# Mixture-of-experts routing in a graph-network kernel: one comparison for the one-hots of both ranks, other matmuls for the positions, two sums on another engine

### What is the reference?

```python
probs_full = jax.nn.softmax(jnp.einsum('th,eh->te', x, router_w), axis=-1)   # [1250, 64]
probs, idx = jax.lax.top_k(probs_full, 2)
flat_e, flat_p = idx.reshape(-1), probs.reshape(-1)
order = jnp.argsort(flat_e, stable=True)
...
pos = arange(N) - offsets[flat_e[order]]     # place of each choice in its expert's queue
keep = pos < 512
gate = where(keep, flat_p[order], 0.0)
out[tok] += (gelu(x @ w1.T + b1) @ w2.T + b2) * gate
```

### What does the change do?

`choose` makes both ranks' one-hots of both tiles with one comparison of 256 columns and adds them with a second instruction. `positions` reads the ranks' one-hots and needs only the first of the two; it has five matmuls as before, three of them now 128 columns wide. The constant 1/(SF·SW) is applied to the probabilities instead of the gate. The sums for the third and fourth pair are made on POOL.

```diff
         @block.gpsimd
             inv_std_2(TILES - 2)
             inv_std_2(TILES - 1)
+            for j in range(PAIRS - 3, PAIRS - 1):
+                pool.wait_ge(pos_made, j + 1)
+                pool.wait_ge(chosen_done, j + 1)
+                chain(pool.tensor_tensor(chosen_sum[:, :], chosen_sum[:, :], chosen[:, 0, :], ALU.add))
+                pool.tensor_tensor(chosen_sum[:, :], chosen_sum[:, :], chosen[:, 1, :], ALU.add).then_inc(sum_done, 1)
...
             def positions(j):
-                pe.wait_ge(chosen_done, j + 1)
                 if j >= 1:
                     pe.wait_ge(sum_done, j)
                     pe.wait_ge(gate_done, j)
-                for u in range(2):
-                    to = p_P[0:ROWS, EXPERTS * u:EXPERTS * (u + 1)]
-                    pe.matmul(to, ones[:, :], chosen_sum[:, :], start=True, stop=False)
-                    if u == 1:
-                        pe.matmul(to, ones[:, :], chosen[:, 0, :], start=False, stop=False)
-                    ins = pe.matmul(to, earlier[:, :], chosen[:, u, :], start=False, stop=True)
+                pe.matmul(p_P[0:ROWS, 0:2 * EXPERTS], ones[:, :],
+                          chosen_sum[:, :].unsqueeze(1).broadcast_to([ROWS, 2, EXPERTS]), start=True, stop=False)
+                pe.wait_ge(ranked_done, j + 1)
+                for rank in range(2):
+                    pe.matmul(p_P[0:ROWS, EXPERTS:2 * EXPERTS], ones[:, :], ranked[:, rank, 0, :], start=False, stop=False)
+                for rank in range(2):
+                    ins = pe.matmul(p_P[0:ROWS, 0:2 * EXPERTS], earlier[:, :],
+                                    ranked[:, rank, :, :].rearrange("p u e -> p (u e)"), start=False, stop=(rank == 1))
                 ins.then_inc(pos_made, 1)
...
             def choose(j):
                 dve.wait_ge(best_done, j + 1)
-                chain(dve.tensor_copy(best_f[:, :, :], best_at[:, :, :]))
+                chain(dve.tensor_copy(best_h[:, :, :], best_at[:, :, :]))
                 if j >= 1:
                     dve.wait_ge(sum_done, j)
-                ts(first_hot[:, 0, :], iota[0:ROWS, 0:EXPERTS], best_f[:, 0, 0:1], None, ALU.is_equal)
-                chain(ts(first_hot[:, 1, :], iota[0:ROWS, 0:EXPERTS], best_f[:, 1, 0:1], None, ALU.is_equal))
-                for u in range(2):
-                    ins = stt(chosen[:, u, :], iota[0:ROWS, 0:EXPERTS], best_f[:, u, 1:2], first_hot[:, u, :],
-                              ALU.is_equal, ALU.add)
-                ins.then_inc(chosen_done, 1)
+                shape = [ROWS, 2, 2, EXPERTS]
+                dve.tensor_tensor(ranked[:, :, :, :], iota[0:ROWS, 0:EXPERTS].unsqueeze(1).unsqueeze(1).broadcast_to(shape),
+                                  best_h[:, :, 0:2].rearrange("p u r -> p r u").unsqueeze(3).broadcast_to(shape),
+                                  ALU.is_equal).then_inc(ranked_done, 1)
+                dve.wait_ge(ranked_done, j + 1)
+                dve.tensor_tensor(chosen[:, :, :], ranked[:, 0, :, :], ranked[:, 1, :, :], ALU.add).then_inc(chosen_done, 1)
 
             def chosen_probs(j):
                 dve.wait_ge(chosen_done, j + 1)
-                dve.tensor_tensor(chosen_p[:, :, :], probs[:, :, :], chosen[:, :, :], ALU.mult).then_inc(chosen_p_done, 1)
+                stt(chosen_p[:, :, :], probs[:, :, :], 1.0 / (SF * SW), chosen[:, :, :], ALU.mult, ALU.mult)\
+                    .then_inc(chosen_p_done, 1)
 
             def gates(j):
...
-                                                   op1=ALU.mult, accum_out=gate[:, u, :])
-                chain(ins)
-                ts(gate_s[:, :, :], gate[:, :, :], 1.0 / (SF * SW), None, ALU.mult).then_inc(gate_done, 1)
+                                                   op1=ALU.mult, accum_out=gate_s[:, u, :])
+                ins.then_inc(gate_done, 1)
...
             result(TILES - 5)
-            sum_chosen(PAIRS - 3)
             xT_low(TILES - 1)
...
             best_two(PAIRS - 1)
-            sum_chosen(PAIRS - 2)
             choose(PAIRS - 1)
             chosen_probs(PAIRS - 1)
             gates(PAIRS - 1)
```

More of the change, by code:

```diff
@@ L201, in gnn_ffn @@
         best_at = sb("best_at", [ROWS, 2, 8], u32)
-        best_f = sb("best_f", [ROWS, 2, 8])
-        first_hot = sb("first_hot", [ROWS, 2, EXPERTS], f16)
+        best_h = sb("best_h", [ROWS, 2, 8], f16)
+        ranked = sb("ranked", [ROWS, 2, 2, EXPERTS], f16)
         chosen = sb("chosen", [ROWS, 2, EXPERTS], f16)
         chosen_sum = sb("chosen_sum", [ROWS, EXPERTS], f16)
-        gate = sb("gate", [ROWS, 2, 1])
         gate_s = sb("gate_s", [ROWS, 2, 1])
@@ L249, in gnn_ffn @@
         probs_done, best_done, chosen_p_done = sem("probs_done"), sem("best_done"), sem("chosen_p_done")
-        chosen_done, sum_done, pos_made, gate_done = sem("chosen_done"), sem("sum_done"), sem("pos_made"), sem("gate_done")
+        ranked_done, chosen_done, sum_done, pos_made, gate_done = sem("ranked_done"), sem("chosen_done"), sem("sum_done"), sem("pos_made"), sem("gate_done")
         hid_hi_done = sem("hid_hi_done")
```

### What did one profiled run look like?

One profiled execution on the slowest core, in us unless ns is written; L12 is line 12 of the kernel. 1 busy time (PEld: TensorE's weight loads), 2 busy tenths in 40 slices (PEclk: granted clock), 3 DMA queues, 4 the chain that ended last, 5 costly groups with the idle time before them and its releaser, 6 DMA issues.

```text
span 179.5 us, 3363 instructions
## 1 busy us (share of the span) xinstructions
PE 167.3 (93%) x1184; PEld 119.5 (67%) x1184; DVE 147.6 (82%) x366; ACT 88.0 (49%) x176; POOL 61.7 (34%) x99
## 2 busy tenths in 40 slices
PE   5999899999999999999999998999999999979960
PEld 3666577777777776765766667776867676847830
DVE  3689899999998989699667848975897789988882
ACT  3682466657546565532013433831774186585800
POOL 6491447836538270390014231111211130440000
PEclk9999999999999999999999999999999999999995
DMA  5967992264685565775100000000100110203033
GB/s 145 318 235 147 356 320 61 54 124 86 113 167 125 101 111 97 147 143 96 54 0 0 4 0 0 0 4 0 59 0 4 57 59 0 61 20 96 20 98 114
DMA packets 21564, 16.13 MB, mean 90 GB/s; under 512 B 15383, under 2 KB 16145, under 8 KB 21546
## 3 DMA queue, kind: packets, MB, share of 16 engines
q1 hardware_dynamic: 21342, 15.66, 35.2%
q0 software_dynamic: 96, 0.23, 0.4%
q10 hardware_dynamic: 108, 0.01, 0.0%
HBM read 10.02 MB, written 5.86 MB: 89 GB/s over the span
## 4 chain that ended last, share of the span: by engine, by line
PE 61%; DVE 18%; POOL 8%; ACT 5%; issue 5%; DVEq 1%; POOLq 0%; ACTq 0%
PE p_A L615 7%; PE p_A L556 5%; PE p_S L592 4%; PE p_S L596 4%; PE p_S L593 4%; PE p_G L592 4%; PE p_G L596 4%; PE p_G L593 4%; POOL rstd L385 3%; DVE wn_raw L840 3%; PE p_G L715 3%; PE p_S L715 2%; PE p_G L716 2%; PE p_S L716 2%; ACT wn_hi L486 2%
## 5 line engine op out<-in xcount | busy, mean ns | idle before, releaser
L384 POOL TENSOR_SCALAR ve<-squares 125x1 f32<-125x1 f32 x20 | 5.2, 260 | 60.7 <-ACT wn_hi L486 42.4
L929 DVE TENSOR_TENSOR hot_row<-places,key_col 128x960 f16<-128x960 f16 (+1 forms) x28 | 20.7, 738 | 3.8 <-PE p_A L615 3.8
L715 PE MATMUL p_G<-g_hi,adj 125*125 125x512 f16 x50 | 19.1, 381 | 0.0
L715 PE MATMUL p_S<-g_hi,adj 125*125 125x512 f16 x50 | 19.0, 380 | 0.0
L716 PE MATMUL p_G<-g_lo,adj 125*125 125x512 f16 x50 | 18.9, 379 | 0.0
L716 PE MATMUL p_S<-g_lo,adj 125*125 125x512 f16 x50 | 18.9, 379 | 0.0
L929 DVE TENSOR_TENSOR hot_col<-places,key_col 128x1008 f16<-128x1008 f16 (+1 forms) x28 | 18.6, 663 | 0.0
L486 ACT ACTIVATE wn_hi<-wn_raw,neg_mean 125x512 f32<-125x512 f32 x10 | 7.2, 720 | 22.8 <-DVE neg_mean L837 22.8
L372 POOL TENSOR_TENSOR x_all<-x_all,bet 125x512 f32<-125x512 f32 x10 | 15.5, 1560 | 8.3 <-DVE hot_col L929 8.3
L615 PEld LDWEIGHTS p_A<-hot_col,hot_row 128*120 128x120 f16 x220 | 14.6, 133 | 2.3
L458 ACT ACTIVATE s_all<-p_S 125x512 f32<-125x512 f32 x10 | 6.0, 597 | 19.8 <-PE p_S L597 18.9
(11 more groups left out here) (178 smaller groups left out, 432.8 us busy)
## 6 DMA issues: line engine op xcount, KB each, us to landing
counts<-count_stage SPq DMA_DIRECT2D x27, 117.2 KB, 4.3
adj<-counts SPq DMA_DIRECT2D x10, 312.5 KB, 4.7
x_all<-in_x SPq DMA_DIRECT2D x10, 256.0 KB, 6.9
result<-s_all SPq DMA_DIRECT2D x10, 224.0 KB
wn_raw<-in_w_neigh_t SPq DMA_DIRECT2D x4, 256.0 KB, 4.5
ws_raw<-in_w_self_t SPq DMA_DIRECT2D x4, 256.0 KB, 5.8
w_raw<-in_w_t SPq DMA_DIRECT2D x2, 512.0 KB, 7.7
result<-s_all SPq DMA_DIRECT2D x10, 26.0 KB
```

What stands on the lines that cost most here:

```text
L715: pe.matmul(p_N[i % 2][0:ROWS, :], adj[:, b, src_tile], g_hi[:, b, :], start=(b == 0), stop=False)
L929: ins = dve.tensor_tensor(hot[:, q, 0:chunks, :].rearrange("p c (r t) -> p c r t", t=2), places[:, 0:n].rearrange("p (r t) -> p r t", t=2) ...
```

### How fast was the old version?

| what | value |
|---|---|
| median of 3 runs | 181.01 us (181.0 to 181.78) |
| the profiled execution's own time | 181.31 us |
| its span | 179.5 us |
| PE busy | 167.3 us, 93% of the span |
| DVE busy | 147.6 us, 82% |
| ACT busy | 88.0 us, 49% |
| POOL busy | 61.7 us, 34% |
| DVE comparison of 960 columns, f16, with a broadcast operand (L929), 28 of them | mean 738 ns |
| DVE multiplication by `chosen`, 128 columns f32 (L1145) | mean 286 ns |
| the two sums of `chosen`, 64 columns f16 (L1160, L1161) | mean 181 and 192 ns |
| PE matmul of 64 columns in `positions` (L768) | mean 223 ns from start to end, a new one every 60 to 70 ns |

### What was expected?

PE was taken to bound the middle, and a chain of waits mostly through DVE the time after about 145 us. Gains of 0.9, 0.4 and 0.2 us, less 0.2 on PE, gave 1.3 us: 179.7 us, range 178.9 to 180.7.

### Faster or slower?

Change in run time: -0.6%.

| | before | changed |
|---|---|---|
| median | 181.00 us (180.85 to 181.78, 6 runs) | 180.05 us (179.80 to 180.35, 6 runs) |
| ratio, 95% interval | | 0.994 [0.9924, 0.9957] |
| the profiled execution's own time | 181.31 us | 179.80 us |
| its span | 179.5 us | 178.0 us |

What follows compares the result with a forecast made beforehand.

Steps and rivals of the forecast that it cites:

- the last pair: End of the kernel: sums leaving DVE, earlier gates and no gate scaling together win 0.9 us.
- the way from the comparison to the gates: Last pair: gates start about 1.1 us after the comparison starts instead of 1.55, 0.4 us won.
- VectorE's time saved in the middle: Middle of the kernel: PE is busy throughout each 10 us stretch, so DVE time saved there is worth nothing.
- the sums that leave VectorE: Last pair: the two sums of chosen move from DVE to POOL, about 0.3 us won.
- 0.2 for the scaling: Last pair: the separate scaling of the gate is gone, 0.2 us with its wait.
- The comparison was put at 0.40 us: In choose, the new 256-column comparison on DVE takes 0.40 us, bounds 0.30 and 0.45.
- The scaling further up: Gate scaling on the chain at 159.31 and 168.34 us, before the last pair: leaving it out wins 0.4 us.
- the third pair's choose, near 147 us: Third pair on DVE: the new choose wins 0.2 us.
- The 0.2 us for wider matmuls: Positions on PE: three of five matmuls go from 64 to 128 columns, costing at most 0.06 us per pair.
- POOL has nothing else to do by then and finishes them in time: Last pair: POOL is free to make the sums of chosen taken from DVE, about 0.3 us there.
- the 181.9 us: Whole kernel, strongest opposing case: slow broadcast comparison, POOL's sums slowing DVE, wider matmuls pushing PE; no gain at the end.
- The milder case: Whole kernel: only part of the gain survives, as other waits take over; no size given.

### Why was the prediction right, and what it mis-sized?

The prediction was 179.7 us (178.9 to 180.7), faster; the kernel took 180.05 us, down from 181.00. What makes it faster is the last pair of tiles, which nothing else covers, where the way from the comparison to the gates fell from 1.55 to 1.05 us, together with one scaling instruction of 0.2 us that stood on the critical chain behind several gates. With the old choose and positions put back alone the kernel took 180.57 us, with the scaling put back alone 180.55 us: each is worth about half a microsecond. That VectorE's time saved in the middle is worth nothing held: the changed kernel's lead over the one before was 0.30 us at 13 us and 0.29 us at 142 us.

- The last pair was forecast to win 0.9 us: 0.3 for the sums that leave VectorE, 0.4 from the comparison to the gates, 0.2 for the scaling. The traces show 0.20, 0.49 and 0.21, so 0.90. The sums were mis-sized: they took 0.31 us on VectorE, but the cast behind them has to wait for `best_at` to finish when nothing stands between, and 0.1 us of them had run in that time. In the whole kernel this gain doesn't show: with both late sums put back on VectorE it took 179.82 us, no more than the changed kernel, as the stop told of below was 0.16 us in that trace and not 0.36. With that stop padded away in both, the sums on VectorE cost 0.19 us by the traces (medians 180.22 and 179.77 us, intervals overlapping). The way from comparison to gates was mis-sized the other way: 1.05 us, where 1.1 was forecast.
- The comparison was put at 0.40 us, within 0.30 and 0.45. It took 0.425. The Trainium skill ("VectorE: DVE Perf Modes", The TRN2 errata) has (N + 151) / 0.96 ns for an fp32 tensor_tensor; for 256 columns at one a cycle an estimate from it is 424 ns, though these are f16, and for the addition of 128 f16 columns, taken at two a cycle, 224 ns. The trace agrees with both, 425 and 225 ns. The Trainium skill ("VectorE: DVE Perf Modes", What auto-detection actually checks) wants 16-bit tensors with step 1 for the doubled rate, and the comparison's second input repeats one element. The trace agrees, though no run tested it apart: another comparison of the kernel before (L929) lays its repeated operand out in pairs of adjacent elements, and takes 408 ns for 480 columns, less than the new one for 256:

```profile
L929 DVE TENSOR_TENSOR hot_row<-places,key_col 128x480 f16<-128x480 f16 x1 | 0.4, 408 | 1.3 <-PE p_A L615 1.3
```

  The forecast's lower bound of 0.30 us was drawn from that line's comparisons of 960 columns (27 of them at 750 ns; 738 is the mean with the one of 480), and so from the faster kind. Its upper bound was given as 0.45 us, but its working, 292 ns and 128 more columns at one per cycle, comes to 425 ns, which is what was measured.
- The scaling further up was forecast at two places, near 159 and 168 us, for 0.4 us. It gave 0.21 us at the first; at the second the lead fell by 0.16 us, as VectorE stood still there (below). A third place, near 142 us, was left out of the sum, as the chain was taken to run through VectorE only from 145 us on; it gave 0.20 us.
- The step that failed is "the third pair's choose, near 147 us, gives 0.2 us". It gave none and lost 0.04 us. The instruction behind it waits for GpSimd's `rstd`, which took 0.71 us beside the new comparison and 0.55 us beside the old ones. With only choose and positions put back it started at 147.75 us without a wait, in the changed kernel at 147.83 us after a wait of 0.18 us. The Trainium skill ("SBUF — State Buffer", Who interferes with whom) says that a VectorE instruction with two SBUF inputs contends with a GpSimd instruction that reads SBUF. The trace agrees: the new comparison has two such inputs and was running when `rstd` began, the old first one (L837) has a single one and a scalar. The old second one (L840) has two as well, but started 0.31 us after `rstd`, which took 0.55 us all the same; so what counted here was what VectorE was doing as `rstd` began. Timeline of POOL, then of DVE, in the kernel before:

```profile
147.56 0.55 POOL L385 TENSOR_TENSOR rstd<-ve,minus_half 125x1 f32<-125x1 f32 x1
```

```profile
147.87 0.48 DVE L840 SCALAR_TENSOR_TENSOR chosen<-iota,best_f,first_hot 125x64 f16<-125x64 f16 x2
```

- The 0.2 us for wider matmuls was a cost that never came. `positions` held PE for 0.26 us before and 0.29 us now, near 118 us, and PE was level again after the next product. The chain of before, then of the changed kernel:

```profile
118.23 0.03 PE p_P L765
118.26 0.06 PE p_P L768
118.32 0.06 PE p_P L765
118.37 0.06 PE p_P L767
118.43 0.06 PE p_P L768
118.49 1.32 PE p_A L556 x6
```

```profile
117.94 0.06 PE p_P L767
117.99 0.09 PE p_P L771 x2
118.08 0.14 PE p_P L773 x2
118.23 1.30 PE p_A L561 x6
```

- That "POOL has nothing else to do by then and finishes them in time" held: its sums for the fourth pair were done at 167.98 us, 3.9 us ahead of the comparison that needs them. Nor did they hold VectorE up there: started 1.8 us later, counted from the start of `positions`, they left its 0.47 us of idle time before the seventh tile's result as it was. In that kernel they did slow one later instruction (`neg_top`) by 0.10 us.
- Not foreseen was that VectorE would stand still for 0.47 us (0.36 more than elsewhere) before the seventh tile's result. Delaying GpSimd's sums left the stop unchanged; 21 one-element memsets at VectorE's start, which only shift its stream of instructions, removed it and moved a packet of instructions on queue 14 from 168.8 to 162.8 us. By the traces of the two kernels the stop costs 0.14 us at the end.

So the forecast 1.3 us were 1.1 us in the traces and 0.95 us in the medians. What is lacking is the third pair's choose (0.2 forecast, about 0.05 lost) and the fourth pair's scaling with the stop (0.2 forecast, 0.16 lost); the place near 142 us (0.2) and the matmuls (0.2) came in for most of it. The range held, but partly by luck, as errors of opposite sign met. Of what could have gone against the forecast, the comparison running well beyond its bound, GpSimd's sums slowing VectorE and PE pushed by wider matmuls did not come about in the changed kernel; the 181.9 us given for them is not added up from terms (without the gain at the end the forecast's own sum is 180.6). The milder case, that other waits take over part of the gain, did, near 147 and 168 us.

What the stop is, is not shown. VectorE has 347, 347, 351 and 352 instructions on the pages, where waits are not counted, of the four kernels that show it (the changed one, and those with GpSimd's sums delayed, with the sums back on VectorE and with the scaling apart), and 357 (old choose), 366 (before), 368 and 370 (padded) in the four that don't. That VectorE then waits for its instructions fits this, but stays open: the packet on queue 14 comes 0.65 us or more after the stop, and the one on queue 8, which starts within 0.2 us of it, starts at 167.4 us with no stop once the memsets are there, and at 167.5 us with none where the old choose is back.

### What carries over to other kernels?

Price an instruction that leaves by how far the one behind it moves up, not by its duration: two short sums of 0.31 us were worth 0.2 by the traces, and a faster choose in front of a wait for another engine was worth nothing. A constant factor belongs in an instruction that runs off the chain: folded into a multiplication beside TensorE's work it cost 1 ns and took 0.2 us out behind three of the gates. An f16 operand that repeats one element is worth laying out in pairs of adjacent elements, as this kernel's other comparison has it: from 225 ns for 128 columns and 408 for 480, both of the faster kind, an estimate for 256 columns is 292 ns instead of 425. No run here tried it on the routing. When a change of a few instructions meets an idle time that no wait explains, add some that do nothing in an idle stretch ahead of it: if it moves or goes, what the changed instructions do is not its cause.

### What did the runs show of the hardware that was not expected?

- Near 167.5 us VectorE stood still for 0.16, 0.19 or 0.47 us, at three different instructions, in four kernels with 347 to 352 instructions of it on their pages. In four with 357 to 370 it did not, two of which had 21 and 19 memsets at the start. The instruction packet on queue 14 started at 168.8 us in the changed kernel, 168.3 with the sums back on VectorE, 169.1 with the scaling apart and 168.3 with GpSimd's sums delayed (that trace runs 0.5 us earlier), at 162.8 us where the stop was padded away, at 166.3 us with the old choose and at 163.7 us before.
- GpSimd's first sum of 64 columns took 0.30 us at 167.29 us, but 0.83 us at 159.63 us, where a VectorE instruction with two SBUF inputs of 500 columns started in the same hundredth. Timeline of POOL, then of DVE, in the changed kernel:

```profile
159.63 0.83 POOL L404 TENSOR_TENSOR chosen_sum<-chosen_sum,chosen 125x64 f16<-125x64 f16 x1
```

```profile
159.63 0.67 DVE L846 SCALAR_TENSOR_TENSOR hot_col<-hot_row,hot_col 128x500 f16<-128x500 f32 x1
```

  GpSimd loses 0.53 us and VectorE nothing (0.67 us there and elsewhere). The other way round, `neg_top` on VectorE took 0.27 us instead of 0.17 where GpSimd's sums had started 0.06 us before it.
- In `positions` two matmuls of 128 columns hold the chain for 0.14 us, one of 64 columns for 0.06 us: 70 ns against 60 each, so twice the width cost 10 ns.
